# The biased attention loop of a transformer tower, by fours instead of twos

## The chip, the cores and the metric

One core of one Trainium2 chip runs the whole program. The metric is the device time of one execution in microseconds.

## The reference

The program is a tower of four stacked models on two images of 256 tokens, 192 features wide. The change is about the four layers of the second one (its names begin with T0 to T3), whose attention has 12 heads of 64 and a bias that depends on the distance of two tokens, computed in float32:

```python
B, S, D, F = (2, 128, 192, 768)
L, H, DK = (4, 12, 64)
...
def relative_position_bias(rel_emb, seq_len):
    ...
    return rel_emb[buckets].transpose(2, 0, 1)[None]
```

For each image and head the layer computes softmax(q k^T + bias) v, with 256 tokens here, and then the product of all heads with the output weights. The tower also has two attentions with heads of 16 and no bias and a decayed attention, which use the same buffers.

## The kernel before

Each engine has a class of its own (`TensorSide`, `ScalarSide`, `VectorSide`, `PoolSide`, `SyncSide`) that runs through the same tower and issues its instructions in the order written; semaphores tie them together. Nothing reorders them.

Attention goes over 24 units, one for each image and head (unit i = image * 12 + head). A unit passes through these steps; j or i is the unit's number, and slots are taken by its remainder:

- Scores (`scores_pair`, L844 to L858; matmuls are issued at L641): TensorE computes 256 x 256 scores of two units into banks i % 4, 64 rows of the array for each unit. It waits until the maxima of the units before were taken.
- Maximum (L1447): VectorE adds the bias, writes the sum into one of four tiles (two in `spare`, two in `xT`) and keeps the row maximum `nmax`. It waits for `p_ready` of unit i-4, whose tile it overwrites.
- Exponentials (`exponentials`, L1202): ScalarE writes `prob`, ring of four. It waits until the transposes of unit i-4 were made, and for the maximum.
- Reciprocal of the row sums (`rden`, L1455) on VectorE, two steps later in its loop; scaling (L1793) on GpSimd in place.
- Transposes (`turn_probs`, L861 to L872): TensorE, four of 128 x 128 for a unit, into bank 6 + j % 2. It waits for the scaling, and until unit j-2 was copied out of the same bank.
- Copy to `probT` (`copy_turned`, L1070 to L1076): ScalarE, but every fourth unit (j % 4 == 3) VectorE; `probT` is a ring of `TRING` = 6.
- Context (`context_group`, L874 to L889): TensorE multiplies two units with the values, 64 columns of the array for each, into bank 4 or 5; VectorE copies it to `ctx` (L1464).

TensorE's loop (`TensorSide._softmax_heads`, L891) takes two units a turn: scores of i and i+1, transposes of i-4 and i-3, context of i-6 and i-5. ScalarE's loop (L1184) also takes two: exponentials of i, copies of i-4 and i-3, exponentials of i+1. VectorE's (L1434) takes one: maximum of i, reciprocal of i-2, copy of i-4 where it is VectorE's, context copy of the pair that ends with i-6. GpSimd scales one unit after the other.

`softmax_start` runs the loops for units 0 to 3, then come the products of the values, then `softmax_heads` runs the rest; from i = 24 on the products of the heads with the output weights (`product_tile`) stand between the last transposes and contexts, the second half of them follows in `_down`.

Of the kernel before, what the change touches and what calls it, by code (L numbers as in the profile page):

```python
# [36 lines left out]
B, SEQ = 2, 256  # L37
# [4 lines left out]
H = 12  # L42
DH = 16
DK = 64
AHEAD = 4
SRING, PRING, TRING, BRING = 4, 4, 6, 4
HEAD_PITCH = 32
RF = 64
SLOTS = 3
# [220 lines left out]
class Side:  # L270
# [334 lines left out]
    def _softmax_heads(self, *a): pass  # L605
# [29 lines left out]
class TensorSide(Side):  # L635
# [238 lines left out]
    def context_group(self, j, dh, bias, v):  # L874
# [13 lines left out]
                            c.probT[:, (j + 1 - group + g) % TRING, kt, :], kt == 0, kt == 1)  # L888
        m.then_inc(self.sem["av_ready"], 1)  # L889

    def _softmax_heads(self, dh, bias, v, first, last, w):  # L891
        c, n = self.c, B * H
        group = self.heads_together(dh)
        self.pe.wait_ge(self.sem["hid_ready"], self.at("hid_ready"))
        for i in range(first, last or n + 6, 2):
            if i < n:
                self.scores_pair(dh, i, bias)
            if i in (n, n + 2):
                name = "max_ready" if bias else "p_ready"
                self.pe.wait_ge(self.sem[name], self.at(name, n - SRING + 1))  # L900
                self.pe.wait_ge(self.sem["o_copied"], self.at("o_copied", H // group))
                m = self.product_tile((i - n) // 2, 0, c.ctxT, w, w.shape[1])
                if i == n + 2:
                    m.then_inc(self.sem["down_ready"], 1)
            if i == 4:
                self.pe.wait_ge(self.sem["v_copied"], self.at("v_copied"))
            for j in (i - 4, i - 3):
                if 0 <= j < n:
                    self.turn_probs(j, bias)
            j = i - 5  # L910
            if j >= 0 and j % group == group - 1:
                self.context_group(j, dh, bias, v)
# [357 lines left out]
class VectorSide(TurnedCopy, LatentCopy, Side):  # L1270
# [163 lines left out]
    def _softmax_heads(self, dh, bias, v_, first, last, w):  # L1434
        c, v, n = self.c, self.dve, B * H
        group = self.heads_together(dh)
        for i in range(first, last or n + 6):
            if i < n:
                self.dve.wait_ge(self.sem["s_ready"], self.at("s_ready", i + 1))
                s = c.bank[i % SRING][:, :].rearrange("p (q k) -> p q k", q=2)  # L1440
                if bias:
                    if i == 0:
                        self.dve.wait_ge(self.sem["bias_loaded"], self.at("bias_loaded"))
                    if i >= BRING:
                        self.dve.wait_ge(self.sem["p_ready"], self.at("p_ready", i - BRING + 1))
                    for qt in range(2):
                        m = v.tensor_tensor_reduce(c.biased(i)[:, qt, :], s[:, qt, :], c.bias[:, qt, i % H, :], -1.0,  # L1447
                                                   3.0e38, ALU.add, ALU.min, c.nmax[:, i, qt:qt + 1])
                else:
                    m = v.tensor_reduce(c.nmax[:, i, :], s, AX.X, ALU.max, negate=True)  # L1450
                m.then_inc(self.sem["max_ready"], 1)
            j = i - 2
            if 0 <= j < n:
                self.dve.wait_ge(self.sem["p_ready"], self.at("p_ready", j + 1))
                v.reciprocal(c.rden[:, j, :], c.rsum[:, j, :]).then_inc(self.sem["rden_ready"], 1)  # L1455
            j = i - 4
            if 0 <= j < n and self.is_spread(j, bias):
                self.copy_turned(j, v.tensor_copy, self.dve, dh, bias)
            j = i - 6
            if j >= 0 and j % group == group - 1:  # L1460
                b, h = divmod(j + 1 - group, H)
                use = j // group
                self.dve.wait_ge(self.sem["av_ready"], self.at("av_ready", use + 1))
                v.tensor_copy(c.ctxT[:, h // group, b * SEQ:b * SEQ + SEQ], c.bank[4 + use % 2][:, 0:SEQ]).then_inc(  # L1464
                    self.sem["o_copied"], 1)
# [797 lines left out]
```

## Time and profile before

| | us |
|---|---|
| runs of before | 1272.5, 1278.4, 1280.87; median 1278.4 |
| the profiled execution | 1278.01 |
| its span | 1276.2 |
| TensorE busy (matmuls) | 1088.7 |
| ScalarE, VectorE, GpSimd busy | 438.4, 531.6, 480.1 |

The span runs from the first to the last instruction that the profile counts; the rest of the execution's time, 1.8 us, lies around it. A row of the timeline begins with the start in us from the start of the span and the duration; in brackets stands how long the engine was idle before and who ended that.
### The profile page before, as it was taken

To read this page: it belongs to the slowest core of one execution; us is meant where nothing else is said; L and a number is where in the kernel's file an instruction comes from. 1 tells how busy PE (TensorE), PEld (TensorE's weight loads), DVE (VectorE), ACT (ScalarE), POOL (GpSimd) and SP (SyncE) were. 2 spreads that over 40 slices of the span, in tenths; PEclk is the share of its full clock that TensorE was granted. 3 is DMA by queue.
4 is the path that set the end of the run, shared out by engine and by line. 5 is a ranking of instruction groups with operands and counts; after the bars stand their busy time and mean duration, and the time that the engine had idled before them with its cause. 6 is when DMAs were issued, how large, how long until landed. Compare 5 with 4: busy or idle time off the path is not lost. (4 is left out here: it accounts for less than half of the span.)

```text
span 1276.2 us, 17500 instructions
## 1 busy us (share of the span) xinstructions
PE 1088.7 (85%) x6498; PEld 908.2 (71%) x6498; DVE 531.6 (42%) x1728; ACT 438.4 (34%) x1101; POOL 480.1 (38%) x513
## 2 busy tenths in 40 slices
PE   0478798979999899999989999997286899879898
PEld 0366687667786789987677689996175798666787
DVE  0032546657437420024644622004975443456431
ACT  0123224627437322215815732221521121146331
POOL 6620233545355323344535433332401423245330
PEclk9998798799999999999999999998776999879999
DMA  6810421011010112331020021323000014200210
GB/s 172 128 64 1 169 107 44 1 50 45 19 69 2 44 69 105 130 118 69 2 86 2 2 87 47 111 83 114 0 1 20 20 37 133 87 1 2 87 44 13
DMA packets 22739, 76.06 MB, mean 60 GB/s; under 512 B 3166, under 2 KB 8798, under 8 KB 22398
## 3 DMA queue, kind: packets, MB, share of 16 engines
q1 hardware_dynamic: 20732, 70.44, 17.3%
q10 hardware_dynamic: 578, 4.20, 0.8%
q8 instruction: 52, 0.85, 0.3%
q0 software_dynamic: 1344, 0.30, 0.2%
q14 instruction: 33, 0.27, 0.1%
HBM read 71.38 MB, written 3.54 MB: 59 GB/s over the span
## 5 line engine op out<-in xcount | busy, mean ns | idle before, releaser
L641 PE MATMUL bank<-xs,parts 128*128 128x512 f32 (+1 forms) x1800 | 381.1, 367 | 32.9 <-DVE xs L1405 8.5
L641 PEld LDWEIGHTS bank<-xs,parts 128*128 128x128 f32 x1800 | 303.9, 197 | 94.2 <-issue 20.2
L641 PE MATMUL bank<-wts,hid 128*128 128x192 f32 x1568 | 268.2, 331 | 14.5 <-DVE bias L1595 3.8
L641 PEld LDWEIGHTS bank<-wts,hid 128*128 128x128 f32 x1568 | 258.2, 192 | 24.2 <-issue 9.0
L1770 POOL TENSOR_SCALAR parts<-raw 128x1536 fp32r<-128x1536 f32 (+5 forms) x60 | 78.7, 1312 | 353.4 <-PE bank L641 140.8
L1772 POOL TENSOR_TENSOR parts<-raw,parts 128x1536 fp32r<-128x1536 f32 (+5 forms) x60 | 181.2, 3020 | 5.0
L1793 POOL TENSOR_SCALAR prob<-prob,rden 128x256 f32<-128x256 f32 x288 | 132.3, 478 | 95.3 <-DVE rden L1455 95.2
L1181 ACT ACTIVATE hid<-bank 128x512 f32<-128x512 f32 x120 | 70.5, 599 | 176.7 <-PE bank L641 176.2
L1783 POOL TENSOR_TENSOR rstd<-ve,neghalfs 128x2 f32<-128x2 f32 x40 | 28.1, 702 | 253.0 <-DVE ve L1344 134.9
L1494 DVE SCALAR_TENSOR_TENSOR x<-bank,cw,x 128x192 f32<-128x192 f32 x64 | 23.8, 413 | 182.7 <-PE bank L641 182.3
L641 PE MATMUL bank<-hid 64*128 64x256 f32 (+2 forms) x592 | 90.3, 427 | 9.3 <-ACT prob L1202 5.6
L870 PE MATMUL bank<-consts,prob 128*128 128x128 f32 x576 | 85.1, 295 | 4.2 <-ACT probT L1075 4.2
L870 PEld LDWEIGHTS bank<-consts,prob 128*128 128x128 f32 x576 | 68.2, 150 | 27.8 <-POOL prob L1793 17.3
L641 PEld LDWEIGHTS bank<-hid 64*128 64x128 f32 (+2 forms) x592 | 55.4, 198 | 38.3 <-issue 19.9
L641 PE MATMUL bank<-probT,vext 128*64 128x256 f32 (+3 forms) x722 | 73.3, 382 | 2.8 <-ACT probT L1075 1.7
L1138 ACT ACTIVATE xs<-bank,cols 128x256 fp32r<-128x256 f32 x40 | 16.8, 470 | 138.3 <-PE bank L718 138.3
L1075 ACT COPY probT<-bank 128x512 f32<-128x512 f32 x96 | 52.8, 575 | 21.8 <-PE bank L870 21.8
L1202 ACT ACTIVATE prob<-spare,nmax 128x256 f32<-128x256 f32 x96 | 48.0, 503 | 35.0 <-DVE nmax L1447 35.0
L1447 DVE CUSTOM_DVE_ANT_0 spare<-bank,bias 128x256 f32<-128x256 f32 x96 | 36.2, 418 | 55.9 <-PE bank L641 50.3
L1202 ACT ACTIVATE prob<-bank,nmax 128x256 f32<-128x256 f32 x96 | 44.9, 480 | 24.3 <-PE bank L870 13.1
L641 PEld LDWEIGHTS bank<-probT,vext 128*64 128x64 f32 (+2 forms) x722 | 33.1, 127 | 24.3 <-issue 11.5
L1181 ACT ACTIVATE hid<-bank,cols 128x512 f32<-128x512 f32 x48 | 31.7, 689 | 50.4 <-PE bank L641 50.4
(242 smaller groups left out, 1262.7 us busy)
## 6 DMA issues: line engine op xcount, KB each, us to landing
raw<-in_T1m_up SPq DMA_DIRECT2D x8, 768.0 KB, 5.2
raw<-in_T3m_up SPq DMA_DIRECT2D x8, 768.0 KB, 5.2
wts<-in_T1m_down SPq DMA_DIRECT2D x8, 576.0 KB, 3.7
wts<-in_T3m_down SPq DMA_DIRECT2D x8, 576.0 KB, 3.7
bias_rows<-reltab SPq DMA_DIRECT2D x1, 3072.0 KB
bias<-bias_rows SPq DMA_DIRECT2D x2, 1536.0 KB, 12.3
raw<-in_T_q SPq DMA_DIRECT2D x4, 768.0 KB, 5.6
raw<-in_T_k SPq DMA_DIRECT2D x4, 768.0 KB, 5.3
```

Of the source, the lines that this page charges most:

```text
L641: return self.pe.matmul(out, lhsT, rhs, start=first, stop=last)
L870: m = self.pe.transpose(c.bank[6 + j % 2][:, kt * SEQ + qt * P:kt * SEQ + qt * P + P], c.prob[:, j % PRING, qt, kt * P:kt * P + P], c.cons ...
L1075: copy(c.probT[:, j % TRING, :, :], c.bank[6 + j % 2][:, :].rearrange("p (k q) -> p k q", k=2)).then_inc(self.sem["pt_spread" if self.is_s ...
L1138: m = self.act.activation(dst, bank, ACT.Copy, scale=scale[:, k:k + 1])
L1181: self.act.activation(c.hid[:, e % 2, m_, :], c.bank[(self.ring + m_) % 4][:, :], func, **kw).then_inc(self.sem["hid_ready"], 1)
L1202: m = self.act.activation(c.prob[:, i % PRING, qt, :], scores, ACT.Exp, bias=c.nmax[:, i, qt:qt + 1], scale=-1.0 if bias else 1.0, accum_o ...
L1447: m = v.tensor_tensor_reduce(c.biased(i)[:, qt, :], s[:, qt, :], c.bias[:, qt, i % H, :], -1.0, 3.0e38, ALU.add, ALU.min, c.nmax[:, i, qt: ...
L1494: m = v.scalar_tensor_tensor(both[:, t, :], out[:, t, :], mode[:, 2 * half + t, :], both[:, t, :], ALU.mult, ALU.add)
L1770: self.pool.tensor_scalar(hi, raw, 1.0, 1.0, ALU.mult, ALU.mult).then_inc(self.sem["half_split"], 1)
L1772: self.pool.tensor_tensor(lo, raw, hi, ALU.subtract).then_inc(self.sem["split_ready"], 1)
L1783: self.pool.tensor_tensor(c.rstd[:, two], c.ve[:, two], c.neghalf[:, two, 0], ALU.pow).then_inc(self.sem["rstd_ready"], 1)
L1793: m = self.pool.tensor_scalar(p, p, c.rden[:, i, qt:qt + 1], 1.0, ALU.mult, ALU.mult)
```

## The change

The biased loop gets a TensorE loop of its own, `fours`. A turn takes four units: scores of i to i+3, transposes of i-4 to i-1, context of the pairs that end with i-7 and i-5. `TRING` becomes 8, for all users of `probT`. VectorE copies the context of a pair three steps later (i-9 instead of i-6). The first product tile with the output weights stands in turn n, the second in turn n+4. ScalarE's and GpSimd's loops stay as they are, and so does what each unit waits for.

```diff
-SRING, PRING, TRING, BRING = 4, 4, 6, 4
+SRING, PRING, TRING, BRING = 4, 4, 8, 4
...
+    def fours(self, v, first, last, w):
+        c, n = self.c, B * H
+        self.pe.wait_ge(self.sem["hid_ready"], self.at("hid_ready"))
+        for i in range(first, last or n + 8, 4):
+            if i < n:
+                self.scores_pair(DK, i, True)
+                self.scores_pair(DK, i + 2, True)
+            if i == 4:
+                self.pe.wait_ge(self.sem["v_copied"], self.at("v_copied"))
+            if i >= n:
+                self.pe.wait_ge(self.sem["max_ready"], self.at("max_ready", n - SRING + 1))
+                self.pe.wait_ge(self.sem["o_copied"], self.at("o_copied", H // 2))
+                m = self.product_tile((i - n) // 4, 0, c.ctxT, w, w.shape[1])
+                if i > n:
+                    m.then_inc(self.sem["down_ready"], 1)
+            for j in range(i - 4, i):
+                if 0 <= j < n:
+                    self.turn_probs(j, True)
+            for j in (i - 7, i - 5):
+                if j >= 0:
+                    self.context_group(j, DK, True, v)
...
     def _softmax_heads(self, dh, bias, v, first, last, w):
         c, n = self.c, B * H
+        if bias:
+            return self.fours(v, first, last, w)
...
-        for i in range(first, last or n + 6):
+        for i in range(first, last or n + (9 if bias else 6)):
...
-            j = i - 6
-            if j >= 0 and j % group == group - 1:
+            j = i - (9 if bias else 6)
+            if 0 <= j < n and j % group == group - 1:
```

TensorE in the middle of a biased loop, one turn of two units before: scores (banks 2 and 3), the transposes of two units (banks 6 and 7), one context.

```order
L641 MATMUL bank2<-hid 128x256
L641 MATMUL bank3<-hid 128x256
L641 MATMUL bank2<-hid 128x256
L641 MATMUL bank3<-hid 128x256
L870 MATMUL bank6<-consts,prob 128x128 x4
L870 MATMUL bank7<-consts,prob 128x128 x4
L641 MATMUL bank4<-probT,vext 64x256 x4
L641 MATMUL bank0<-hid 128x256
```

And one turn of four units in the changed kernel:

```order
L641 MATMUL bank0<-hid 128x256
L641 MATMUL bank1<-hid 128x256
L641 MATMUL bank0<-hid 128x256
L641 MATMUL bank1<-hid 128x256
L641 MATMUL bank2<-hid 128x256
L641 MATMUL bank3<-hid 128x256
L641 MATMUL bank2<-hid 128x256
L641 MATMUL bank3<-hid 128x256
L870 MATMUL bank6<-consts,prob 128x128 x4
L870 MATMUL bank7<-consts,prob 128x128 x4
L870 MATMUL bank6<-consts,prob 128x128 x4
L870 MATMUL bank7<-consts,prob 128x128 x4
L641 MATMUL bank4<-probT,vext 64x256 x4
L641 MATMUL bank5<-probT,vext 64x256 x4
```

The third and the fourth unit's transposes moved up behind those of the first two, into the same two banks, with no scores or context between.

VectorE in the same loop, two steps (maxima of two units) before; `nmax<-bank2,bias` is the maximum with its bias, in two halves, the copy from bank 7 is the transposed unit that VectorE takes:

```order
L1447 ISA xT,nmax<-bank2,bias 128x256
L1447 ISA nmax 128x1
L1447 ISA xT,nmax<-bank2,bias 128x256
L1447 ISA nmax 128x1
L1455 RECIPROCAL rden<-rsum 128x2
L1447 ISA xT,nmax<-bank3,bias 128x256
L1447 ISA nmax 128x1
L1447 ISA xT,nmax<-bank3,bias 128x256
L1447 ISA nmax 128x1
L1455 RECIPROCAL rden<-rsum 128x2
L1075 COPY probT<-bank7 128x512
L1464 COPY ctx<-bank4 128x256
```

And the same two steps in the changed kernel:

```order
L1473 ISA xT,nmax<-bank2,bias 128x256
L1473 ISA nmax 128x1
L1473 ISA xT,nmax<-bank2,bias 128x256
L1473 ISA nmax 128x1
L1481 RECIPROCAL rden<-rsum 128x2
L1490 COPY ctx<-bank4 128x256
L1473 ISA xT,nmax<-bank3,bias 128x256
L1473 ISA nmax 128x1
L1473 ISA xT,nmax<-bank3,bias 128x256
L1473 ISA nmax 128x1
L1481 RECIPROCAL rden<-rsum 128x2
L1101 COPY probT<-bank7 128x512
```

The context copy moved ahead of the second unit's maximum, so that this maximum and the copy of `probT` stand behind its wait.

## Rows read from the trace of the kernel before

**Rows 1.** The page: busy us, share and instructions of each engine.

```profile
PE 1088.7 (85%) x6498; PEld 908.2 (71%) x6498; DVE 531.6 (42%) x1728; ACT 438.4 (34%) x1101; POOL 480.1 (38%) x513
```

**Rows 2.** Windows, first biased loop: us; busy PE, PEld, DVE, ACT, POOL; PEclk; DMA.

```profile
294.90:335.20 40.30, 39.14 (x297) 27.05 (x297) 25.52 (x122) 29.50 (x98) 20.21 (x44) 1.00 0.01 4
```

**Rows 3.** Waits from 294.9 to 335.22 us: total, times, longest.

```profile
PE bank L870 <- ACT probT L1075: 0.5, 1, 0.5
```

**Rows 4.** Timeline of TensorE in the first biased loop.

```profile
285.82 2.00 PE L641 MATMUL bank<-hid 64*128 64x256 f32 x16 [0.78 <-ACT hid L1172]
287.75 7.22 PE L641 MATMUL bank<-parts,xs 128*128 128x384 f32 x40
294.90 1.14 PE L641 MATMUL bank<-hid 64*128 64x256 f32 x8
...
306.84 1.13 PE L641 MATMUL bank<-hid 64*128 64x256 f32 x8
307.90 1.09 PE L870 MATMUL bank<-consts,prob 128*128 128x128 f32 x8
308.93 1.08 PE L641 MATMUL bank<-probT,vext 128*64 128x256 f32 x8
309.94 1.14 PE L641 MATMUL bank<-hid 64*128 64x256 f32 x8
...
325.46 2.22 PE L641 MATMUL bank<-wts,ctx 128*128 128x192 f32 x12
327.51 1.04 PE L870 MATMUL bank<-consts,prob 128*128 128x128 f32 x8
...
332.52 1.99 PE L641 MATMUL bank<-probT,vext 128*64 128x256 f32 x16
335.22 4.14 PE L641 MATMUL bank<-wts,ctx 128*128 128x192 f32 x24 [0.72 <-DVE ctx L1464]
```

**Rows 5.** Timeline of all engines, turns of units 4 and 6.

```profile
297.87 1.04 ACT L1075 COPY probT<-bank 128x512 f32<-128x512 f32 x2
...
298.58 1.11 PE L870 MATMUL bank<-consts,prob 128*128 128x128 f32 x8 [0.46 <-ACT probT L1075]
```

**Rows 6.** Timeline of all engines, turns of units 12 and 14.

```profile
308.01 0.42 DVE L1447 CUSTOM_DVE_ANT_0 spare<-bank,bias 128x256 f32<-128x256 f32 x1 [0.58 <-PE bank L641]
...
308.70 0.16 DVE L1455 RECIPROCAL rden<-rsum 128x2 f32<-128x2 f32 x1
...
308.82 0.51 ACT L1202 ACTIVATE prob<-spare,nmax 128x256 f32<-128x256 f32 x1 [0.55 <-DVE nmax L1447]
308.93 0.63 PEld L641 LDWEIGHTS bank<-probT,vext 128*64 128x64 f32 x8 [0.16 <-issue]
...
308.95 1.84 POOL L1793 TENSOR_SCALAR prob<-prob,rden 128x256 f32<-128x256 f32 x4 [1.27 <-DVE rden L1455]
...
309.81 1.05 ACT L1075 COPY probT<-bank 128x512 f32<-128x512 f32 x2
...
310.06 0.42 DVE L1464 COPY ctx<-bank 128x256 f32<-128x256 f32 x1 [0.45 <-PE bank L641]
...
312.63 0.67 DVE L1075 COPY probT<-bank 128x512 f32<-128x512 f32 x1
```

**Rows 7.** Timeline at the end of the first unbiased loop.

```profile
256.82 1.04 PE L870 MATMUL bank<-consts,prob 128*128 128x128 f32 x8
257.46 0.58 ACT L1075 COPY probT<-bank 128x512 f32<-128x512 f32 x1 [2.46 <-PE bank L870]
```

**Rows 8.** Timeline at the start of the first unbiased loop.

```profile
217.22 1.34 PE L641 MATMUL bank<-hid 32*128 32x256 f32 x8 [2.81 <-ACT prob L1202]
...
218.49 1.97 PE L870 MATMUL bank<-consts,prob 128*128 128x128 f32 x8
...
219.70 0.47 ACT L1202 ACTIVATE prob<-bank,nmax 128x256 f32<-128x256 f32 x1 [0.80 <-PE bank L870]
```

**Rows 9.** Window in the first unbiased loop; columns as in rows 2.

```profile
218.00:219.00 1.00, 1.00 (x7) 0.51 (x4) 0.48 (x1) 0.90 (x4) 0.33 (x1) 0.51 0.97 369
```

## The prediction

> **What bounds the kernel now.** I read the page first: TensorE is busy for 85% of the span, no other engine for half of it [rows 1], so a change pays or costs where TensorE works or waits. Then the window over the first of the four biased loops (the other three run the same code on the same shapes): TensorE is busy in 39.14 of 40.30 us and at a granted clock of 1.00, that is 2.4 GHz; ScalarE is busy for 29.50 us, VectorE 25.52, GpSimd 20.21 [rows 2]. The waits inside it say the same: TensorE waited once for ScalarE, 0.5 us, for a copy of transposed probabilities [rows 3]. The timeline shows why a change is tried at all: three kinds of block take turns, scores, transposes, context, each start to start 1.06, 1.03 and 1.01 us (306.84, 307.90, 308.93, 309.94), a turn of two units in 3.10 us, four units in 6.20 us [rows 4]. One loop, from the scores of unit 4 to the first of the last products, runs from 294.90 to 335.22: 40.32 us [rows 4].
>
> **What merging blocks gives.** Two pairs of scores stand back to back already, ahead of the values: 285.82 to 287.75 is 1.93 us, against 2 x 1.06 = 2.12, so a merge gives 0.19. A double context block takes 1.99 where a single one takes 1.08 with 1.01 start to start [rows 4], so start to start it is 1.99 - 0.07 = 1.92 and a merge gives 0.10. No double transpose block is in the trace; between blocks the weight loads sit idle for 0.17 us ahead of a context block [rows 6], and I take 0.17 for that merge (bounds 0 and 0.23, the latter were a block only 0.8 us of work). A loop gets 5 merges of scores, 6 of transposes, 5 of context: 5 x 0.19 + 6 x 0.17 + 5 x 0.10 = 2.5 us, in four loops 10 us. If nothing else happened this would be the gain: 1278.0 - 10 = 1268.
>
> The trace has this as idle time at a change of block. The Trainium skill (TensorEngine Tiling (Array Packing), Key Properties) says that changing the tiling mode, not just the tile, drains TensorE; scores, transposes and context here use 64x128, 128x128 and 128x64 of the array. By that rule fewer changes of block are all gain, which the sum below contradicts.
>
> **What it costs: a transpose now waits for a copy that was far ahead.** The transposes of unit j go into bank 6 + j % 2 and wait until unit j-2 was copied out. Before, a context and a scores block stood between the second transpose of a turn and the third; now units j, j+1, j+2, j+3 are transposed in a row. The copy of unit i-4 stands on ScalarE behind the exponentials of unit i, and these wait for the transpose of unit i-4, because they overwrite its probabilities (ring of four). So between the transposes of i-4 and those of i-2 there is now, bare: exponentials of i, then the copy. The lags, with s = 0 at the start of a turn of four:
> - Scores of four units: 0 to 1.93, transposes of i-4 start at 1.93.
> - From there ScalarE may start after 0.64 (transposes at 256.82, ScalarE takes unit 22 up at 257.46) [rows 7]: 2.57. The exponentials of i also need their maximum. It is ready at 1.98 by today's turn (scores 306.84, exponentials 308.82) [rows 4, 6], so this isn't last.
> - Both halves of the exponentials: 308.82 to 309.81, 0.99 [rows 6]: copy of i-4 starts at 3.56.
> - From the start of a copy to the transpose that waits for it 0.71: copies at 297.87, transposes of unit 2 at 298.58 [rows 5], which is also the one wait of [rows 3]. That wait happens today with a whole scores block between. Transposes of i-2 start at 4.27. Without the wait they would start at 1.93 + 0.86 = 2.79: TensorE stands for 1.48 us.
> - The second copy follows 0.48 later (two copies from 297.87 take 1.04, one 0.56 [rows 5]); the transposes of i-1 may start at 4.75 and would by themselves at 4.73: nothing.
> - From the start of this pair to the context 1.05 (1.03 today, and the 0.02): 5.32. Two context groups, 1.92: the turn ends at **7.24 us, against 6.20**: +1.04.
>
> What else might be last, looked at in turn. GpSimd: it starts scaling unit i-2 at 2.11 (308.95) and takes 1.84 for two units [rows 6], so i-1 is done at 3.95; VectorE now copies a context between the two maxima, which moves it to about 4.1: before 4.75, hidden. VectorE: at step i+2 it stands for the context of i-7, which TensorE issues at 5.32 only; its first group is seen 1.13 later (308.93 to 310.06) [rows 6], 6.45, the copy ends at 6.8, and behind it are queued the maximum of i+3 (308.01 to 308.70 is 0.69; to 7.5), the reciprocal of i+1 (0.16) and the copy of i-1 (0.67, 312.63): VectorE is free at about 8.35, and the next maximum can start 1.17 (306.84 to 308.01) into the turn, at 7.24 + 1.17 = 8.41 [rows 4, 6]. The next turn's second pair of scores needs the maximum of i+3 at 8.20, and it is there at 7.5. So all fits: by 0.06 us for the next maximum, which itself has 0.6 us before the exponentials behind it (9.81 from s = 0) would be late. ScalarE: four exponentials and three copies from 2.57 end near 8.6, before 9.81. Bank 4 or 5 and the ring of eight copies are free a whole turn ahead. The ring of eight elsewhere (unbiased loops, decayed heads) takes away waits for context of which the trace has hardly any: 0.
>
> **The sum for one loop.** Turn of unit 4 has no context: 1.93 + 0.64 + 0.99 + 0.71 + 1.05 = 5.32. The turn of unit 8 follows so soon that the exponentials of 8 wait for those of 7, 0.08: 7.32. Units 12, 16, 20: 3 x 7.24 = 21.72. At the end (i = 24) there are no exponentials: product tile 2.05 (325.46 to 327.51), transposes of 20 at 2.05, copy at 2.69, transposes of 22 at 2.69 + 0.71 = 3.40 (stall 0.44), context at 4.45, second tile at 6.37, last contexts at 8.42, and from these to the last products 2.70 as today (332.52 to 335.22) [rows 4]: 11.12. Together 5.32 + 7.32 + 21.72 + 11.12 = 45.48 against 40.32, **+5.16 us a loop, +20.6 us for four**. The profiled execution took 1278.01 us (span 1276.2), the median of the three runs is 0.4 more: 1278.4 + 20.6 = **1299.0 us**.
>
> Bounds: every term of the turn is read from one or two places; by 0.05 each, five of them, 0.25 a turn, 5.5 turns, four loops: 5.5 us either way; with the transpose merge at its bounds 4 us less or 1 us more (the stall swallows it, so it barely counts). Own range 1291 to 1307.
>
> **Rivals.**
> 1. *The copy comes in time, only the merges count.* 10 us less, 1268. For it: ScalarE is idle for 11 of 40 us in the loop [rows 2]. Against: idle time elsewhere doesn't help a chain that starts only when the transpose of i-4 is done, and in [rows 5] the wait is there with more cover. 5%. Something between, with the chain partly covered, 1268 to 1290: 7%.
> 2. *VectorE becomes the bound.* Its slack is 0.06 us at the next maximum, 0.6 at the next exponentials. If the context copy it stands for comes late by 1.1 us or its queue is longer than I have it, each turn grows by some 0.5: 5 x 4 x 0.5 = 10 us more, 1309. It decides once VectorE ends a turn later than 8.95. 10%.
> 3. *The clock falls.* Today's unbiased loop shows what that costs. After a wait of 2.81 us TensorE resumed at 217.22, and from 218 to 219 us the granted clock is 0.51, i.e. 1.2 GHz; eight transposes then took 1.97 instead of 1.09, and ScalarE took them up after 1.21 (218.49 to 219.70) instead of 0.64 [rows 7 to 9]. A turn of four at that clock would be 3.86 + 1.21 + 0.99 + 0.71 + 1.90 + 3.84 = 12.5, 5.3 more than 7.24. Once a loop that is 21 us, 1320; in every turn over 100. Against it: my pause is 1.48 us, half of that wait, and the loop is at 1.00 throughout today [rows 2]. 12%. The Trainium skill (TensorE: Matmul & The Clock Gate, Part 4) says that transposes don't count as busy for the clock gate the way matmuls do; by that rule the stretch without counted work is not the pause but all from 1.93 to 5.32, 3.39 us. No row here tells the two apart, since today no block of transposes is longer than 1.1 us.
>
> **How the numbers follow.** My own case has 66%, the rivals 5 + 7 + 10 + 12. About 1% is what a measurement here can tell from no change. The borders are 1265.6 and 1291.2. Faster by over 1%: 0.04, nearly all of the 5 of rival 1, whose 1268 lies close to the border. Within 1%: 0.09, the 7 between and the lowest of my own case. Slower: 0.87. The range of 8 in 10 leaves out most of rivals 1 and half of 3: 1286 to 1320.
>
> **What would show it.** In the changed profile: the transposes in blocks of sixteen with a pause of about 1.5 us in their middle, put down to ScalarE's copy; turns of 7.2 us; scores double blocks of 1.93; the sum of TensorE's waits for that copy some 5 x 1.48 + 0.44 = 7.8 us a loop, 31 in all; ScalarE's idle time ahead of exponentials ended by TensorE's transposes, not by the maximum. If turns are of 5.7 us the pause isn't there and I'm wrong; if the granted clock is under 1.00 between 295 and 345 us, rival 3 holds; if TensorE's transposes wait for GpSimd or scores for VectorE, rival 2.

## The result and the profile after

| | us |
|---|---|
| kernel before, median of 4 runs | 1279.59 |
| changed kernel, median of 4 runs (1291.98 to 1304.32) | 1298.64 |
| ratio, 95% interval | 1.0156, 1.0106 to 1.0205 |
| changed kernel, profiled execution, and its span | 1291.98, 1290.2 |

The change makes the kernel slower by 1.6%, 19 us. In all ratios of this document, executions over 1.5% above the fastest of the same kernel are left out as slow (three of ten in the run without copies, one of ten with split turns); the medians hold all of them. The page of the changed kernel, busy time by engine, then the group of the transposes (busy, mean ns | idle before them, and what ended most of it), and last that group on the page of the kernel before:

```profile
PE 1077.0 (83%) x6498; PEld 905.7 (70%) x6498; DVE 531.1 (41%) x1728; ACT 437.9 (34%) x1101; POOL 480.5 (37%) x513
...
L870 PE MATMUL bank<-consts,prob 128*128 128x128 f32 x576 | 83.5, 290 | 31.3 <-ACT probT L1101 30.0
```

```profile
L870 PE MATMUL bank<-consts,prob 128*128 128x128 f32 x576 | 85.1, 295 | 4.2 <-ACT probT L1075 4.2
```

TensorE is busy for 11.7 us less than before [rows 1] and the program takes longer, so the time is in waits. One group holds what was added: 31.3 us ahead of transposes, against 4.2 before, 30.0 of it ended by ScalarE's copies. The windows over the first and the last biased loop (columns as in rows 2):

```profile
289.92:335.75 45.83, 37.94 (x298) 27.78 (x297) 25.50 (x122) 29.40 (x98) 20.32 (x44) 1.00 0.01 4
...
704.00:750.00 46.00, 38.30 (x299) 27.87 (x297) 25.48 (x123) 29.40 (x98) 20.31 (x44) 1.00 0.01 1
```

The loop has grown from 40.32 to 45.83 us, while VectorE, ScalarE and GpSimd have the work of [rows 2]. The granted clock is 1.00 in it. Waits from 294 to 342 us (us in total, times, longest); TensorE's two rows are the same for the loop itself, 289.92 to 335.75:

```profile
PE bank L870 <- ACT probT L1101: 6.8, 5, 1.4
...
ACT prob L1228 <- PE bank L870: 3.6, 3, 1.2
...
PE bank L870 <- POOL prob L1819: 0.3, 1, 0.3
```

Before it was one wait of 0.5 us [rows 3]; now five of up to 1.4. And ScalarE now waits for transposes ahead of its exponentials. The timeline of TensorE, the same places as in [rows 4]:

```profile
289.92 2.00 PE L641 MATMUL bank<-hid 64*128 64x256 f32 x16
...
295.35 2.00 PE L641 MATMUL bank<-hid 64*128 64x256 f32 x16
...
302.65 2.00 PE L641 MATMUL bank<-hid 64*128 64x256 f32 x16
304.58 1.09 PE L870 MATMUL bank<-consts,prob 128*128 128x128 f32 x8
307.04 1.11 PE L870 MATMUL bank<-consts,prob 128*128 128x128 f32 x8 [1.37 <-ACT probT L1101]
308.08 1.95 PE L641 MATMUL bank<-probT,vext 128*64 128x256 f32 x16
309.96 2.00 PE L641 MATMUL bank<-hid 64*128 64x256 f32 x16
...
324.58 2.22 PE L641 MATMUL bank<-wts,ctx 128*128 128x192 f32 x12
326.63 1.04 PE L870 MATMUL bank<-consts,prob 128*128 128x128 f32 x8
328.00 1.12 PE L870 MATMUL bank<-consts,prob 128*128 128x128 f32 x8 [0.33 <-POOL prob L1819]
...
335.75 4.14 PE L641 MATMUL bank<-wts,ctx 128*128 128x192 f32 x24 [0.73 <-DVE ctx L1490]
```

A turn of four units runs from 302.65 to 309.96: 7.31 us, against 6.20. Scores take 1.93 (302.65 to 304.58), the transposes 3.50 with a pause in their middle, context 1.88 (308.08 to 309.96). All engines in the turn that starts at 309.96 show the pause's cause:

```profile
311.12 0.42 DVE L1473 CUSTOM_DVE_ANT_0 spare<-bank,bias 128x256 f32<-128x256 f32 x1
...
311.89 1.10 PE L870 MATMUL bank<-consts,prob 128*128 128x128 f32 x8
...
312.07 0.93 POOL L1819 TENSOR_SCALAR prob<-prob,rden 128x256 f32<-128x256 f32 x2 [0.65 <-DVE rden L1481]
...
312.64 0.51 ACT L1228 ACTIVATE prob<-spare,nmax 128x256 f32<-128x256 f32 x1 [1.19 <-PE bank L870]
...
313.64 1.05 ACT L1101 COPY probT<-bank 128x512 f32<-128x512 f32 x2
...
314.32 0.90 PEld L870 LDWEIGHTS bank<-consts,prob 128*128 128x128 f32 x8 [1.57 <-POOL prob L1819]
314.35 1.11 PE L870 MATMUL bank<-consts,prob 128*128 128x128 f32 x8 [1.37 <-ACT probT L1101]
...
316.52 0.42 DVE L1490 COPY ctx<-bank 128x256 f32<-128x256 f32 x1 [2.59 <-PE bank L641]
...
318.44 0.42 DVE L1473 CUSTOM_DVE_ANT_0 spare<-bank,bias 128x256 f32<-128x256 f32 x1
```

Read it as a chain. Transposes of i-4 and i-3 start at 311.89. ScalarE waited 1.19 us for the first of them and starts the exponentials of i at 312.64, 0.75 later; the copies start at 313.64, 1.00 later; the transposes of i-2 at 314.35, 0.71 later. GpSimd was done with the two halves of unit i-2 at 313.00 (312.07 and 0.93), and the maximum, begun at 311.12, takes the 0.7 us of [rows 6]: neither is last. The row of the weight loads names GpSimd for its 1.57 us, but GpSimd had been done for 1.3 us when they started. VectorE waits 2.59 us for a context ahead of its copy at 316.52, as foreseen, and its next maximum at 318.44 is 1.17 after the next scores start (317.27), as before: that wait hides.

From the first scores of a biased loop to its last products (ahead of the values it is the same in both) there are 49.40 us before (285.82 to 335.22) and 54.90 in the changed kernel, in each of the four loops: 4 x 5.50 = 22.0 us. The two profiled executions differ by 14.0 only, because of something else that changes from run to run. The window over the first unbiased loop, before and then after:

```profile
213.26:260.50 47.24, 41.85 (x302) 28.34 (x301) 28.25 (x68) 28.94 (x108) 25.21 (x49) 0.78 0.05 18
```

```profile
212.51:255.37 42.86, 37.17 (x301) 25.45 (x301) 28.09 (x68) 28.84 (x108) 25.20 (x49) 0.88 0.05 19
```

The loop left 1.2 GHz sooner in this run (the granted clock is 0.50 from about 218 to 238 us before, and to 228 after), and so is 4.4 us shorter, with as much work. Most of the rest of the 8 us lies between the last biased loop and the second unbiased one (402.2 us before, 399.6 after); what made that stretch shorter was not looked into. The medians, 19.05 apart, are read with their interval, 13.6 to 26.2 us, which holds the 22.0.

### The profile page after: what moved, and what is told of

Same layout as the page of the kernel before. It is cut to its first block and busy times, and to the rows that moved or that the text cites. A ratio compares the mean times of both kernels' runs of the same rounds, so it can differ in the third digit from the quotient of the medians.

```text
span 1290.2 us, 17486 instructions
## 1 busy us (share of the span) xinstructions
PE 1077.0 (83%) x6498; PEld 905.7 (70%) x6498; DVE 531.1 (41%) x1728; ACT 437.9 (34%) x1101; POOL 480.5 (37%) x513
## 5 line engine op out<-in xcount | busy, mean ns | idle before, releaser
L870 PE MATMUL bank<-consts,prob 128*128 128x128 f32 x576 | 83.5, 290 | 31.3 <-ACT probT L1101 30.0
L641 PE MATMUL bank<-hid 64*128 64x256 f32 (+2 forms) x592 | 82.7, 412 | 9.3 <-ACT prob L1228 5.6
L641 PE MATMUL bank<-probT,vext 128*64 128x256 f32 (+3 forms) x722 | 68.0, 374 | 2.8 <-ACT probT L1101 1.7
L1490 DVE COPY ctx<-bank 128x256 f32<-128x256 f32 x60 | 25.1, 418 | 76.6 <-PE bank L641 76.6
```

What stands on the lines that cost most here:

```text
L641: return self.pe.matmul(out, lhsT, rhs, start=first, stop=last)
L870: m = self.pe.transpose(c.bank[6 + j % 2][:, kt * SEQ + qt * P:kt * SEQ + qt * P + P], c.prob[:, j % PRING, qt, kt * P:kt * P + P], c.cons ...
```

## The experiments

Theory A is the prediction's: four transposes in a row make TensorE wait for a copy that stands on ScalarE behind exponentials, which themselves wait for the first transpose. B: two banks can't carry four transposes in a row, in whatever order ScalarE works, or the turn of four costs elsewhere. C: GpSimd or VectorE sets the turn. A turn below is one of four units in the middle of a loop. A loop is from the first scores of a biased loop to its last products; with the early reciprocal it is that of the later three, the first is 0.5 longer. The ratios of the experiments are to executions of the kernel before in the same session (their medians are 1279.8 and 1280.1 us) and are not quotients of the medians in the table.

| run | turn, us | loop, us | median, us | ratio to before, 95% |
|---|---|---|---|---|
| before | 6.20 | 49.40 | 1279.6 | 1 |
| changed | 7.31 | 54.90 | 1298.6 | 1.0156 (1.0106 to 1.0205) |
| copies first | 6.64 | 52.0 | 1289.1 | 1.0086 (1.0041 to 1.0131) |
| reciprocal early only | 7.31 | 55.7 | 1307.0 | 1.0198 (1.0153 to 1.0242) |
| copies first, reciprocal early | 6.28 | 51.5 | 1290.8 | 1.0079 (1.0048 to 1.0111) |
| no copies, reciprocal early | 5.70 | 47.7 | 1277.2 | 0.9937 (0.9902 to 0.9972) |
| split turns | 5.86 | 48.26 | 1275.4 | 0.9986 (0.9945 to 1.0027) |
| split turns, first by twos | 5.86 | 47.55 | 1271.6 | 0.9943 (0.9912 to 0.9974) |
| before, ring of eight | 6.21 | 49.39 | 1278.3 | 0.9993 (0.9962 to 1.0024) |

### ScalarE copies first

```diff
-            if i < n:
+            first_copies = bias and i % 4 == 0
+            if i < n and not first_copies:
                 self.exponentials(i, bias)
             for j in (i - 4, i - 3):
                 if j >= 0 and not self.is_spread(j, bias):
                     self.copy_turned(j, self.act.copy, self.act, dh, bias)
+            if i < n and first_copies:
+                self.exponentials(i, bias)
             if i < n:
                 self.exponentials(i + 1, bias)
```

> The changed kernel, but where ScalarE's loop reaches a unit i with i % 4 == 0 it copies the transposed units i-4 and i-3 before the exponentials of i. Theory A (the stall of TensorE is the exponentials of i standing ahead of the copy of i-4): the copy starts 1.00 us earlier, the transposes of i-2 start 3.39 us into the turn and not 4.39; then GpSimd, done with unit i-1 at 4.11, is last, so the transposes of i-1 start at 4.26 and the turn is 6.72 us instead of 7.31. From the first scores of a biased loop to its last products 54.90 - 5 x 0.59 = 51.95 us, in all some 10 us above the kernel before (1290). Theory B (two banks are too few for four transposes in a row, whatever ScalarE does first): turns stay at 7.3 us, 1299 to 1301. Theory C (VectorE or GpSimd already sets the turn): unchanged too, but with waits for GpSimd in the transposes.

The timeline of all engines in one of its turns:

```profile
313.44 1.10 PE L870 MATMUL bank<-consts,prob 128*128 128x128 f32 x8
...
313.62 2.01 POOL L1822 TENSOR_SCALAR prob<-prob,rden 128x256 f32<-128x256 f32 x4 [0.65 <-DVE rden L1484]
...
314.13 1.07 ACT L1101 COPY probT<-bank 128x512 f32<-128x512 f32 x2 [1.13 <-PE bank L870]
...
314.86 0.63 PE L870 MATMUL bank<-consts,prob 128*128 128x128 f32 x4 [0.33 <-ACT probT L1101]
...
315.69 0.65 PE L870 MATMUL bank<-consts,prob 128*128 128x128 f32 x4 [0.20 <-POOL prob L1822]
...
318.15 2.00 PE L641 MATMUL bank<-hid 64*128 64x256 f32 x16
```

The copies start at 314.13, 0.69 after the transposes, and the next transposes 0.73 after that. So B doesn't explain the pause: with ScalarE's order changed and nothing else, it shrinks from 1.37 to 0.33. But only the transposes of i-2 go then (four records from 314.86); those of i-1 wait for GpSimd, at 315.69, as foreseen: it is what is late next. The turn is 6.64 (311.51 to 318.15; 6.72 foreseen), the loop 52.0 (51.95 foreseen). That the loop agrees so well is in part luck: five turns were to gain 0.59 each, but unit 4's gains 0.84 and unit 8's 0.04 (it takes 7.26), because ScalarE is then still busy with units 6 and 7, and the others gain 0.67. Undoing this one piece gives back 2.9 of 5.5 us a loop, without touching TensorE.

### The reciprocal early, with and without the copies first

```diff
-            j = i - 2
+            j = i - (1 if bias else 2)
             if 0 <= j < n:
                 self.dve.wait_ge(self.sem["p_ready"], self.at("p_ready", j + 1))
...
-        for i in range(max(first - 2, 0), last - 2 if last else n):
+        lag = 1 if bias else 2
+        for i in range(max(first - lag, 0), last - lag if last else n):
```

> As the run with the copies first, and VectorE takes the reciprocal of unit i-1 right behind the maximum of i (before: of i-2), in the biased loops only, with GpSimd's loop cut to match. Theory A: GpSimd is done with i-1 about 3.0 us into the turn, the second copy (start 3.16) is last, transposes of i-1 start at 3.87, the turn is 6.33 us, a loop 50.0 us, the total some 2 us above the kernel before (1282). If GpSimd was not what came next, this equals the run with the copies first. If the early reciprocal blocks VectorE (it stands there for the exponentials of i), turns are longer than in that run.

> The changed kernel with VectorE's reciprocal one step earlier, ScalarE's order as in the change. Theory A: GpSimd's scaling is not what the transposes wait for as long as the copy stands behind the exponentials, so turns stay at 7.31 us; the turns of units 4 and 8 may lose a little, as in the run with copies first and this. Theory C (GpSimd sets the turn): turns fall to 6.7 us or less.

TensorE's timeline with both edits:

```profile
310.12 1.13 PE L641 MATMUL bank<-hid 64*128 64x256 f32 x8 [1.11 <-DVE nmax L1476]
...
315.54 2.00 PE L641 MATMUL bank<-hid 64*128 64x256 f32 x16
...
318.89 1.12 PE L870 MATMUL bank<-consts,prob 128*128 128x128 f32 x8 [0.33 <-ACT probT L1101]
...
321.81 2.00 PE L641 MATMUL bank<-hid 64*128 64x256 f32 x16
```

The turn is 6.28 (315.54 to 321.81; 6.33 foreseen), the wait for GpSimd is gone. But this is still not under the 6.20 of before. From transposes to transposes the trip through one copy takes 1.43 us (317.46 to 318.89), where eight transposes by themselves take 0.86 (1.89 less 1.03, from the run without copies below). So a part of B stands: with two banks and this way of copying, four units in a row wait some 0.57 us a turn even when the copy goes first, and that is all that merging gives. And TensorE with the early reciprocal alone:

```profile
311.30 2.00 PE L641 MATMUL bank<-hid 64*128 64x256 f32 x16
...
315.68 1.11 PE L870 MATMUL bank<-consts,prob 128*128 128x128 f32 x8 [1.36 <-ACT probT L1101]
...
318.60 2.00 PE L641 MATMUL bank<-hid 64*128 64x256 f32 x16
```

The turn stays at 7.30 with its pause: C falls, GpSimd is not what the changed kernel waits for. What I had wrong is the price of this edit at the start of a loop: 50.0 foreseen, 51.5 measured with both. VectorE waits 2.02 us for the exponentials of unit 4 ahead of the maxima of units 6 and 7, so the scores of 10 and 11 wait 1.11 us (310.12), and the turn of unit 8 takes 7.66 (307.88 to 315.54). The values ahead of the scores of unit 4 take 0.35 us longer as well, and in the first loop they wait another 0.5. That eats most of what the shorter turns give, and the two together are no better than the copies first alone.

### No copies

```diff
-        if j >= 2:
+        if j >= 2 and not bias:
             name, k = self.copy_count(j - 2, bias)
...
-        for k in (j - 1, j):
+        for k in () if bias else (j - 1, j):
             name, count = self.copy_count(k, bias)
...
     def copy_turned(self, j, copy, eng, dh, bias):
         c, group = self.c, self.heads_together(dh)
+        if bias:
+            return
```

The counts of the copies that later waits go by are set to match, and the reciprocal is early as above.

> The changed kernel with the early reciprocal; it leaves out all copies of transposed probabilities in the four biased loops (context reads what lies in the tiles), and TensorE waits for none. It prices the merged blocks with no stall. Theory A: turns of 1.93 + 1.9 + 1.88 = 5.7 us, a loop 46.5 us, total 10 to 12 us below the kernel before (1268). Rival: merging gives less than read from the rows, or GpSimd or VectorE holds the turn at 6.2 us or more even so.

TensorE's timeline of one turn:

```profile
316.45 2.00 PE L641 MATMUL bank<-hid 64*128 64x256 f32 x16
318.38 1.97 PE L870 MATMUL bank<-consts,prob 128*128 128x128 f32 x16
320.27 1.95 PE L641 MATMUL bank<-probT,vext 128*64 128x256 f32 x16
322.15 2.00 PE L641 MATMUL bank<-hid 64*128 64x256 f32 x16
```

Sixteen transposes in a row take 1.89 (318.38 to 320.27), which is 2 x 1.03 - 0.17: a merge gives what was taken for it. The turn is 5.70 with no pause. This is what merging all three kinds is worth with the stall away: 0.50 us a turn, 49.40 - 47.7 = 1.7 us a loop. The loop was foreseen at 46.5; what was left out there is again the early reciprocal. In the second loop the values take 0.36 longer than in the changed kernel (9.43 against 9.07 from the first scores to those of unit 4) and the turn of unit 8 takes 6.75 (399.87 to 406.62) instead of 5.70, together 1.4. Without that, an estimate, a loop would be 3.1 us shorter than before: 2.6 from the merges and some 0.5 from the wait of [rows 5], which is gone too. The total says less: the ratio 0.9937 is some 8 us (10 to 12 foreseen), but the medians of the session are only 2.6 apart. The run leaves out work, so it is a price and no kernel.

### Split turns

```diff
-            for j in range(i - 4, i):
+            for j in (i - 4, i - 3):
                 if 0 <= j < n:
                     self.turn_probs(j, True)
             for j in (i - 7, i - 5):
                 if j >= 0:
                     self.context_group(j, DK, True, v)
+            for j in (i - 2, i - 1):
+                if 0 <= j < n:
+                    self.turn_probs(j, True)
```

> The changed kernel with another order on TensorE alone: scores of four, transposes of i-4 and i-3, both contexts, transposes of i-2 and i-1; ScalarE as in the change. Theory A: the two contexts (1.88 us) cover the exponentials and the copy, the transposes of i-2 start at 4.85 where the copy allows 4.39; no wait, turns of 5.9 us (6.20 before), only unit 4's turn, which has no context, keeps its stall. A loop 48.8 us against 49.39 before and 54.90 in the change: total 2 to 3 us below the kernel before. Theory B (something else in the turn of four, as the maxima of four units or VectorE's late context copy, costs it): turns stay well above 6.2 us.

TensorE's timeline of one turn:

```profile
300.89 2.00 PE L641 MATMUL bank<-hid 64*128 64x256 f32 x16
302.82 1.09 PE L870 MATMUL bank<-consts,prob 128*128 128x128 f32 x8
303.85 1.95 PE L641 MATMUL bank<-probT,vext 128*64 128x256 f32 x16
305.73 1.09 PE L870 MATMUL bank<-consts,prob 128*128 128x128 f32 x8
306.75 2.00 PE L641 MATMUL bank<-hid 64*128 64x256 f32 x16
```

No pause: the transposes of i-2 start 4.84 after the scores (300.89 to 305.73), later than the 4.39 at which the copy lets them go in the changed kernel. The turn is 5.86, under the 6.20 of before. Maxima, context copies, ring and ScalarE's order are those of the changed kernel, so nothing of those costs anything in a turn; what the change loses, it loses by where the second pair of transposes stands. In total this can't be told from the kernel before (0.9986), as the loop is only 1.1 us shorter (48.26; 48.8 foreseen) and its first turn still has the pause.

### Split turns, the first turn by twos

```diff
             if i < n:
                 self.scores_pair(DK, i, True)
-                self.scores_pair(DK, i + 2, True)
             if i == 4:
                 self.pe.wait_ge(self.sem["v_copied"], self.at("v_copied"))
+                self.turn_probs(0, True)
+                self.turn_probs(1, True)
+                self.scores_pair(DK, 6, True)
+                self.turn_probs(2, True)
+                self.turn_probs(3, True)
+                continue
+            if i < n:
+                self.scores_pair(DK, i + 2, True)
```

> The order of the run with split turns, but the first turn after the values goes by twos as before (scores 4, 5, transposes 0, 1, scores 6, 7, transposes 2, 3), since without contexts nothing covers the copy there. Theory A: that turn is 4.7 us (as before: 294.90 to 299.62) instead of 5.43, the wait in it 0.46 instead of 1.37; a loop is 48.26 - 0.7 = 47.5 us against 49.39 before, total 7 us below the kernel before, ratio 0.994. Rival: the loop gains this, but the total can't be told from the kernel before, as the stages at 1.2 GHz shift by as much.

```profile
294.67 1.14 PE L641 MATMUL bank<-hid 64*128 64x256 f32 x8
...
298.35 1.11 PE L870 MATMUL bank<-consts,prob 128*128 128x128 f32 x8 [0.46 <-ACT probT L1111]
299.39 2.00 PE L641 MATMUL bank<-hid 64*128 64x256 f32 x16
...
305.25 2.00 PE L641 MATMUL bank<-hid 64*128 64x256 f32 x16
...
333.16 4.14 PE L641 MATMUL bank<-wts,ctx 128*128 128x192 f32 x24 [0.73 <-DVE ctx L1500]
```

The rows are TensorE's: the first turn takes 4.72 (294.67 to 299.39), the loop 47.55 from 285.61 to 333.16. The ratio is 0.9943, 7 us, its interval clear of 1: a version faster than both kernels, if by little.

### The ring of eight alone

```diff
-SRING, PRING, TRING, BRING = 4, 4, 6, 4
+SRING, PRING, TRING, BRING = 4, 4, 8, 4
```

> The kernel before with a ring of eight transposed copies instead of six, nothing else. Theory A: no wait ended on that ring, so loops of 49.39 us as before and a ratio of 1.000 within the noise. Rival: the deeper ring, or the addresses that it moves, is worth some us in the unbiased loops or the decayed heads and is part of what the change does.

TensorE in the biased loop of the kernel before with this ring:

```profile
308.27 1.14 PE L641 MATMUL bank<-hid 64*128 64x256 f32 x8
...
311.38 1.13 PE L641 MATMUL bank<-hid 64*128 64x256 f32 x8
...
333.55 4.14 PE L641 MATMUL bank<-wts,ctx 128*128 128x192 f32 x24 [0.72 <-DVE ctx L1464]
```

Two units in 3.11 us, the loop 49.39 (from 284.16), the ratio 0.9993: the ring costs and gives nothing that can be measured.

## Why the prediction came out as it did

- **The bound.** TensorE without waits in the biased loops, three kinds of block in turn: as read. All of the change's effect lies there.
- **The merges.** Scores 1.93, as read. Double context 1.88 against 1.92 taken. Transposes 1.89 in the run without copies, 0.17 saved, as taken. In the changed kernel the transposes' merge can't be seen, since the pause swallows it.
- **The stall.** Its mechanism is shown, by the order of ScalarE alone (copies first) and by the order of TensorE alone (split turns). Of its terms, exponentials and copy to transpose were right (0.99 and 0.71, measured 1.00 and 0.71). The lag from the transposes' start to ScalarE was taken as 0.64, and is 0.75 here: that is the term that was mis-sized, 0.11 a turn. It was read where a copy waits and products with the full array stand ahead; here exponentials wait and scores stand ahead. The run with copies first tells the two apart: a copy behind scores starts after 0.69. So 0.05 comes with what stands ahead and 0.06 with the kind of instruction that waits. The turn came out at 7.31 against 7.24, as the contexts were 0.04 shorter than taken.
- **The pause.** By the measure of the sum the stall is 2.46 - 0.86 = 1.60, not 1.48; the difference is the same lag. The profile gives 1.37 for it, as it counts idle time from the modelled end of the last record and the sum from when the next could have started. So the foreseen 31 us of waits in all look right on the page (31.3) by chance: 27.3 and 1.3 are in the biased loops, the other 2.7 in the unbiased ones (2.3 before).
- **Unit 4's turn** 289.92 to 295.35, 5.43 (5.32), **unit 8's** 295.35 to 302.65, 7.30 (7.32: the 0.08 for the exponentials of 7 isn't there, they end within the longer lag), **the end** 324.58 to 335.75, 11.17 (11.12). There the profile names GpSimd for the wait of 0.33 at 328.00. ScalarE's copy (started 327.27, plus 0.71) lets go at 327.98 as well, and with the early reciprocal the same wait of 0.33 stands there and is put down to that copy, so both end it.
- **The sum** is 5.50 a loop against 5.16, 22.0 against 20.6 in all. That the median fell on the forecast to half a microsecond is chance: the loops cost 1.4 us more, and the interval of the medians' difference is over 12 us wide.
- **Rival 1** (the copy in time): excluded by the pause. Its price holds as far as can be told: by the run without copies the merges are worth 2.6 us a loop (an estimate, as said there), some 10 in all, as taken.
- **Rival 2** (VectorE): not there, though it is near: VectorE is free at 318.30, 0.14 ahead of the next maximum at 318.44 (0.06 foreseen). With the early reciprocal VectorE does hold up TensorE, at the start of a loop only.
- **Rival 3** (the clock): not there. (Its price set the 1.21 of an exponential at 1.2 GHz against the 0.64 of a copy; like for like it is 0.75.) All four loops are at 1.00, although in each turn TensorE has 3.50 us of nothing but transposes with the pause inside (304.58 to 308.08). The rule of the Trainium skill (TensorE: Matmul & The Clock Gate, Part 4), that transposes don't count as busy the way matmuls do, would make those 3.50 us a stretch without counted work; if they were one, it did not bring the clock down in any of the four loops. The trace gives the rule no support as a danger for this loop.

## What to carry to other kernels

Making blocks longer saves the idle time between them, 0.1 to 0.2 us a change here, but takes away the other blocks that covered a round trip through other engines; write down that round trip with its lags (here 2.46 us from transposes to the next transposes) and keep that much other work of the same engine between. Merge the kinds whose operands were ready long ago (scores, context) and split the kind that hands its bank on. If a wait is left, look first at what stands ahead of the awaited instruction on its own engine: here ScalarE's order was worth 2.9 of the 5.5 us lost in a loop, and of the versions that leave nothing out only the other order on TensorE (contexts between the transposes) made the turn shorter than before.

## What the runs showed of the hardware

- The lag from the start of transposes to ScalarE's first instruction depends on what stood ahead on TensorE and on what waits on ScalarE. A copy starts 0.64 us behind products of full 128x128 tiles (326.63 to 327.27) and 0.69 behind scores of 64-row tiles (313.44 to 314.13, copies first); exponentials start 0.75 behind such scores (311.89 to 312.64).
- Transposes follow the granted clock: eight take 1.97 us at 0.51 [rows 8 and 9] and 1.09 at 1.00, though stretches of only transposes, 3.50 us with the pause inside, did not lower it.
- The first unbiased loop, whose code the change and the experiments leave alone but for the ring, took 42.86 us in the changed kernel's profiled execution, 47.23 in the run with copies first and early reciprocal (221.07 to 268.30) and 51.67 in the one without copies (220.36 to 272.03), at mean granted clocks of 0.88, 0.78 and 0.70. The kernel before took 47.24, with the ring of eight 42.84, so it isn't the ring. One such step, 4.4 us, is nearly what a biased loop loses by the change, so effects of this size are read from the loops of the trace and only then from the totals.
